# Three borders of a one-chip perceiver kernel: keys turned earlier, a weight group split in pieces, and a tail with an order of its own

## The chip, the cores and the metric

The kernel runs on the eight cores of one Trainium2 chip, each with an eighth of the batch (16 of 128 items, 512 rows of 256) and all the weights; the cores don't exchange anything. A time is the device time, in microseconds (us), of the slowest core. TensorE (PE) multiplies, VectorE (DVE), ScalarE (ACT) and GpSimd (POOL) work element by element, SyncE (SP) issues most of the DMAs. Engines run their own instruction lists in order and wait for each other on semaphores. Products accumulate in PSUM banks of 512 columns.

## The reference, cut to what matters

```
x = x + xattn(layernorm(x), ctx_512)     # 16 heads over 257 keys per item, keys and queries rotated
x = x + slots(layernorm(x))              # below
x = x + ffn(layernorm(x))                # routed experts, top 2 of 8, a shared one, gelu(x) @ core_w

def slots(hidden):
    q, k, v, s = heads of hidden @ Wq, @ Wk, @ Wv, clip(hidden @ Ws, -32, 32)
    z = cumlogsumexp(s, time); g = exp(z[t-1] - z[t]); p = exp(s - z)
    for each t: hk = hk * g_t + k_t p_t;   ok_t = q_t hk
    pv = softmax(ok)
    for each t: hv = hv * g_t + p_t v_t;   ov_t = pv_t hv
    o = rms_normalised(ov) * g_norm_weight * silu(hidden @ Wg)
    return o @ Wo
```

Sequences are 32 long, so four items fill a tile of 128 rows, and the recurrences are done as masked products.

## The kernel before, in words

`perceiver_block` runs four stages one after the other, with a barrier and a clearing of semaphores between them: `make_queries`, `attend`, `slot_attention`, `experts`.

**make_queries** folds the weights of the first attention and makes the rotated queries, two heads at a time, in steps t = -3 to 16. Near its end it keeps four quarters of `omap` (folded Wo) from PSUM; the last product (L327) belongs to step 15 and waits for the last rotation. GpSimd has rotated the first 12 of the 16 batches' keys by then.

**attend** goes over 32 units u, two (j = 0, 1) for each batch b. `over_units` calls `step(t, at)` for t = -5 to 35; `at(o)` is the unit t + o, so a unit passes through the steps: turn the batch's keys (at(5), L490), with a ScalarE copy of the high part (L550) and a VectorE subtraction for the low part (L650); scores (at(3), L500), peak (L627), exponentials (L567); scaling by the inverse sum (at(2), L644); transposed weights (at(0), L511), copied half by ScalarE (L555), half by VectorE (L632); context (at(-1), L526); after every fourth batch the projection (at(-3), L536). `keys_t` has two buffers, one per batch in turn. Meanwhile GpSimd rotates the last keys, waits for weight group 0 of the slot stage and for all small loads, scales the group's `wo` part by norm_w / 2, and splits the group, part by part, in a high and a low half (L589, L591: a rounded copy, and the rest). SyncE issues norm_w first, then the masks, group 0, the small loads and group 1.

**slot_attention** goes over 16 units: unit u uses weight group n = u // 4 and row tile i = u % 4; groups 1 to 3 are split during units of the group before. Steps run from t = -3 to 19. A unit's chain: slots and their sums (`s_ps`), first product (`first`), `ok`, its shift and softmax (`prob`, `prob_z`), second product, head product (`head_ps`), squares, `mean_sq`, `root` (GpSimd), scaled `heads`, their transposition (`qk_ps`) and split, projection (`out_ps`), addition to x. With group 3 a tile's x is complete: statistics, normalised row, transposition (`vg_ps`, L985), copy and Gelu on ScalarE (L1080, L1082), core product (L1018) and addition (L1219). In the last steps `mix` sums a table for the experts in `s_ps` (L866, L868). The order of all this is that of the `if at(...)` clauses in each engine's `step`, the same in the last steps as in the middle, with a few exceptions for the last unit.

**experts** starts with L1285 behind the barrier.

## Time and profile before

| | |
|---|---|
| median of 3 runs (all) | 451.8 us (451.15 to 454.0) |
| the profiled execution: time; span of its slowest core, 2 | 451.22 us; 449.3 us |
| spans of cores 0 to 7 | 444.3, 441.4, 449.3, 444.7, 444.8, 447.0, 446.6, 441.7 us |
| mean granted TensorE clock, cores 0 to 7 | 0.981, 0.981, 0.969, 0.973, 0.973, 0.965, 0.969, 0.981 |
| busy on core 2: PE, DVE, ACT, POOL | 89%, 62%, 47%, 37% |
| borders of the stages on core 2 | 96.6, 207.3, 398.2 us |

How to read it: each core's profile runs from its first to its last instruction; the execution's own time has 1.9 us around the longest span. The busy share is a mean over stages with different limits. The granted clock is TensorE's, as a share of 2.4 GHz; it is either full or half at a time (2.4 or 1.2 GHz), and a mean over a stretch lies between. In a timeline a row is a run of equal instructions of an engine with their start, duration and count; in brackets is how long the engine sat idle before it, and what released it. A table of stretches has in each row the stretch, its length, the busy time of each engine (with its count of instructions), the granted clock, the DMA engines' share and GB/s.

### The profile page before, as it was taken

What the parts mean: (1) busy time and instruction counts of PE and PEld (TensorE: products, weight loads), DVE (VectorE), ACT (ScalarE), POOL (GpSimd) and SP (SyncE); (2) the same over time, 40 slices, a digit from 0 to 9 for tenths busy, and PEclk for the clock granted to TensorE, in tenths of its full rate; (3) what the DMA queues carried; (4) which work ended last, traced back from release to release, by engine and by line L of the source; (5) the groups of instructions that cost most, each with busy time, mean ns of one, the idle gap of its engine ahead of it and who ended that gap; (6) DMA issues with size and microseconds to landing.
All of it is one profiled execution on the core that took longest, in us unless ns stands there. A gap on an engine that the chain in (4) does not pass through costs nothing. (4 is left out here: it accounts for less than half of the span.)

```text
span 449.3 us, 11218 instructions; the slowest of 8 cores (441.4 to 449.3 us)
## 1 busy us (share of the span) xinstructions
PE 398.5 (89%) x4389; PEld 296.0 (66%) x4389; DVE 279.9 (62%) x642; ACT 212.8 (47%) x590; POOL 167.4 (37%) x168
## 2 busy tenths in 40 slices
PE   0899899959799989978999989999999976979996
PEld 1554444437566766747777878888888855747985
DVE  3256876728996868652476676777777677425242
ACT  2343343337554646452446555566555645126331
POOL 1076687641950020000364574455554442120000
PEclk9999999987969999999999999999999999969999
DMA  7936100028300000004200230041003000000001
GB/s 194 294 99 207 35 3 1 1 57 267 131 3 1 0 1 3 1 0 128 85 1 4 86 128 3 4 134 41 3 1 126 3 2 3 0 1 1 1 1 47
DMA packets 6311, 23.62 MB, mean 53 GB/s; under 512 B 2175, under 2 KB 3892, under 8 KB 5236
## 3 DMA queue, kind: packets, MB, share of 16 engines
q1 hardware_dynamic: 5972, 22.84, 16.5%
q8 instruction: 35, 0.57, 0.5%
q14 instruction: 16, 0.13, 0.1%
q10 hardware_dynamic: 288, 0.08, 0.1%
HBM read 22.39 MB, written 0.52 MB: 51 GB/s over the span
## 5 line engine op out<-in xcount | busy, mean ns | idle before, releaser
L827 POOL TENSOR_TENSOR group_low<-staging,group_high 128x512 fp32r<-128x512 f32 (+1 forms) x18 | 33.4, 1868 | 36.2 <-ACT group_high L1099 36.2
L567 ACT ACTIVATE a_weights<-a_score_ps,a_peak 128x257 f32<-128x257 f32 x64 | 29.5, 468 | 8.7 <-DVE a_peak L627 8.6
L511 PE MATMUL a_weight_ps<-ident,a_weights 128*86 128x128 f32 x192 | 29.0, 290 | 5.0 <-DVE a_weights_t L632 5.0
L300 PE MATMUL q_big_ps<-q_q_full,staging 128*96 128x512 f32 x64 | 30.4, 597 | 2.8 <-ACT q_q_full L212 1.5
L379 DVE TENSOR_TENSOR q_straight<-q_big_ps,q_crossed 96x512 f32<-96x512 f32 x32 | 20.5, 680 | 19.4 <-POOL q_crossed L250 19.3
L70 PE MATMUL s_vg_ps<-group_low,rows_high 128*128 128x512 f32 x64 | 28.1, 439 | 1.7 <-ACT s_values L1065 1.7
L250 POOL TENSOR_TENSOR q_crossed<-q_crossed,sin_q 96x1024 f32<-96x1024 f32 x10 | 23.5, 2356 | 15.7 <-ACT q_crossed L222 15.7
L644 DVE TENSOR_SCALAR a_weights<-a_weights,a_inverse 128x257 f32<-128x257 f32 x64 | 27.5, 473 | 1.1
L1201 DVE RECIPROCAL s_inv_z<-s_s_ps 128x256 f32<-128x256 f32 x16 | 28.0, 1748 | 0.0
L627 DVE TENSOR_REDUCE a_peak<-a_score_ps 128x2 f32<-128x514 f32 x32 | 22.0, 687 | 9.2 <-PE a_score_ps L500 9.1
L511 PEld LDWEIGHTS a_weight_ps<-ident,a_weights 128*86 128x86 f32 x192 | 20.4, 128 | 10.9 <-issue 8.9
L1193 DVE SCALAR_TENSOR_TENSOR s_heads<-s_head_ps,s_root,s_gate 128x128 f32<-128x128 f32 x64 | 18.0, 345 | 14.0 <-POOL s_root L805 14.0
L1030 ACT ACTIVATE s_prob<-s_ok 128x256 f32<-128x256 f32 x16 | 6.7, 417 | 42.0 <-DVE s_ok L1160 42.0
L555 ACT ACTIVATE a_weights_t<-a_weight_ps 86x384 f32<-86x384 f32 x32 | 15.6, 487 | 21.8 <-PE a_weight_ps L511 21.8
L526 PE MATMUL a_context_ps<-a_weights_t,keys 86*64 86x256 f32 x192 | 24.8, 394 | 0.7 <-ACT a_weights_t L555 0.7
L364 DVE TENSOR_TENSOR q_big_ps<-q_big_ps,cos_q 96x1024 f32<-96x1024 f32 x16 | 19.6, 1224 | 9.2 <-ACT q_crossed L222 8.9
L72 PE MATMUL s_vg_ps<-group_high,rows_high 128*128 128x512 f32 x64 | 25.2, 394 | 0.0
L71 PE MATMUL s_vg_ps<-group_high,rows_low 128*128 128x512 f32 x64 | 25.2, 393 | 0.0
L1315 PEld LDWEIGHTS e_y_ps<-staging,e_hidden 128*128 128x128 f32 x168 | 21.6, 191 | 3.4 <-ACT e_hidden L1357 1.7
L1357 ACT ACTIVATE e_hidden<-e_hidden_ps,e_b 128x512 f32<-128x512 f32 x21 | 14.3, 687 | 19.7 <-PE e_hidden_ps L72 19.7
L1315 PE MATMUL e_y_ps<-staging,e_hidden 128*128 128x128 f32 x168 | 22.4, 277 | 0.9 <-ACT e_hidden L1357 0.8
L598 POOL TENSOR_TENSOR rstd<-moments,minus_half 128x1 f32<-128x1 f32 x3 | 1.7, 561 | 56.7 <-DVE moments L661 56.7
(253 smaller groups left out, 1146.3 us busy)
## 6 DMA issues: line engine op xcount, KB each, us to landing
staging<-in_slot_w SPq DMA_DIRECT2D x4, 2304.0 KB, 10.3
staging<-in_wq SPq DMA_DIRECT2D x4, 512.0 KB, 7.2
fold_w<-in_xwo_t SPq DMA_DIRECT2D x1, 2048.0 KB, 9.9
staging<-in_ffn_a SPq DMA_DIRECT2D x1, 1856.0 KB, 9.7
staging<-in_wkq SPq DMA_DIRECT2D x4, 384.0 KB, 7.3
staging<-in_ffn_b SPq DMA_DIRECT2D x1, 1344.0 KB, 7.2
staging<-in_ctx SPq DMA_DIRECT2D x2, 576.0 KB, 13.6
fold_w<-in_fold SPq DMA_DIRECT2D x1, 1024.0 KB, 10.5
```

The source lines that it names most:

```text
L70: pe.matmul(out, high, moving_low, start=start, stop=False, **options)
L71: pe.matmul(out, low, moving_high, start=False, stop=False, **options)
L72: return pe.matmul(out, high, moving_high, start=False, stop=stop, **options)
L250: pool.tensor_tensor(crossed[h % 2][:, :, :, :], crossed[h % 2][:, :, :, :], over_batches(rotation["sin_q"][:, :, :]), ALU.mult).then_inc( ...
L300: last = pe.matmul(big_ps[h % 2][0:QC, c, :], wkq_raw[k % 2][:, j, c * QC:(c + 1) * QC], q_full[h % 2][:, :], start=True, stop=True)
L511: last = pe.transpose(weight_ps[0:LN, e, c * P:(c + 1) * P], weights[u % NW][:, e, c * LN:(c + 1) * LN], ident[:, :])
L526: last = pe.matmul(context_ps[e * CD:(e + 1) * CD, 0:NJ * P], keys[:, b, c, :], weights_t[b % 2][:, e, c, :, :].rearrange("p j r -> p (j r ...
L567: last = act.activation(weights[u % NW][:, e, 0:L], score_ps[u % 2][:, e, 0:L], ACT.Exp, bias=peak[:, u % NW, e:e + 1], accum_out=total[:, ...
L644: last = dve.tensor_scalar(weights[u % NW][:, e, 0:L], weights[u % NW][:, e, 0:L], inverse[:, u % NW, e:e + 1], None, ALU.mult)
L827: pool.tensor_tensor(low, part_of(staging[m % 2], part), high.bitcast(F32), ALU.subtract).then_inc(low_ready[part], 1)
L1201: dve.reciprocal(inv_z[u % 2][:, :], s_ps[:, 256:256 + GM]).then_inc(s["inv_z_ready"], 1)
L1315: last = pe.matmul(y[:, k * FL:(k + 1) * FL], hidden[n % 3][:, k * P:(k + 1) * P], w2[:, n, :], start=opens[n] and k == 0, stop=closes[n], ...
```

## The change

Three edits at three borders.

1. **Keys.** The keys of batches 0 and 1 are turned in step 15 of make_queries, in the banks q_ps[0] and q_ps[1], and split there by ScalarE and VectorE; `keys_t` is handed to attend, whose steps start at t = -3, and whose counts of turned keys are lower by `TURNED` = 2.
2. **Pieces.** GpSimd no longer splits weight group 0. In attend's steps 5 to 22 ScalarE copies one piece of 256 columns (of 4608) at the end of its step, and VectorE subtracts it in the next step, between the peak and the weights copy. The factor norm_w / 2 of the `wo` pieces is applied by both, from `half_norm`, which VectorE makes ahead of its first step, behind a wait for norm_w's load.
3. **Tail.** The loop of slot_attention ends at t = 14. What was done in steps 15 to 19 is written out as one list for each engine. The mixing chunks are spread over five places; the head product of unit 14 goes to `vg_ps` and its heads are transposed in `slot_ps`; unit 15's heads are split into the free high and low halves of weight group 0's buffers, which group 2 shares (`split[0]`); the final rows are transposed in a pair bank; `square_sum`, `eps_sum`, `mean_sq` and `root` get two buffers.

```diff
-def make_queries(..., queries, keys, raw, ...
+def make_queries(..., queries, keys, keys_t, raw, ...
+        turns_at = {H - 1: (0, 1)}
...
@@ make_queries, ScalarE @@
+                for b in turns_at.get(t, ()):
+                    act.wait_ge(s["keys_turned"], b + 1)
+                    act.activation(keys_t[b][:, 0, :], q_ps[b][:, 0:LC * LN], ACT.Copy).then_inc(s["keys_high_ready"], 1)
...
@@ make_queries, TensorE, ahead of the product of step 15 @@
+                for b in turns_at.get(t, ()):
+                    pe.wait_ge(s["quarter_kept"], 2)
+                    pe.wait_ge(s["keys_ready"], 1)
+                    for c in range(LC):
+                        for e in range(2):
+                            last = pe.matmul(q_ps[b][e * CD:(e + 1) * CD, c * LN:(c + 1) * LN], keys[:, b, c, :], ident[0:LN, 0:LN], start=True, stop=True)
+                    last.then_inc(s["keys_turned"], 1)
...
@@ attend @@
-            for t in range(-5, units + 4):
+            for t in range(-3, units + 4):
+        PIECE = 256
+        first_piece_at = 5
...
-                if at(5) and at(5)[1] == 0:
+                if at(5) and at(5)[1] == 0 and at(5)[0] >= TURNED:
...
@@ attend, ScalarE, end of the step @@
+                n = piece_at(t)
+                if n is not None:
+                    if n == 0:
+                        act.wait_ge(group_loaded[0], 16)
+                    if n * PIECE == wo_from:
+                        act.wait_ge(s["half_norm_ready"], 1)
+                    scale = half_norm[:, 0:1] if n * PIECE >= wo_from else 1.0
+                    act.activation(columns_of(split[0], n), columns_of(staging[0], n), ACT.Copy, scale=scale).then_inc(s["piece_high_ready"], 1)
...
@@ attend, GpSimd @@
-            pool.wait_ge(group_loaded[0], 16)
             pool.wait_ge(s["others_loaded"], everything)
-            pool.tensor_scalar(wo, wo, norm_w[:, 0:1], 0.5, ALU.mult, ALU.mult).then_inc(s["wo_scaled"], 1)
-            for n, part in enumerate(PARTS):
-                pool.tensor_copy(high, part_of(staging[0], part)).then_inc(s["part_high_ready"], 1)
-                pool.tensor_tensor(low, part_of(staging[0], part), high.bitcast(F32), ALU.subtract)
...
@@ attend, VectorE, ahead of the steps @@
             last.then_inc(s["padded"], 1)
+            dve.wait_ge(s["norm_loaded"], 16)
+            dve.tensor_scalar(half_norm[:, :], norm_w[:, :], 0.5, None, ALU.mult).then_inc(s["half_norm_ready"], 1)
+            dve.wait_ge(s["half_norm_ready"], 1)
...
@@ attend, VectorE, between peak and weights copy @@
+                n = piece_at(t - 1)
+                if n is not None:
+                    dve.wait_ge(s["piece_high_ready"], n + 1)
+                    if n * PIECE >= wo_from:
+                        dve.scalar_tensor_tensor(low, whole, half_norm[:, 0:1], high, ALU.mult, ALU.subtract)
+                    else:
+                        dve.tensor_tensor(low, whole, high, ALU.subtract)
...
@@ slot_attention @@
-            for t in range(-3, units + 4):
+            for t in range(-3, units - 1):
+        LAST = units - 1
+        def head_bank(u):
+            return vg_ps if u == LAST - 1 else head_ps
+        def turned_bank(u):
+            return slot_ps if u == LAST - 1 else qk_ps
...
@@ GpSimd, the tail @@
+            over_z(LAST - 1)
+            pool.wait_ge(group_loaded[1], 32)
+            pool.tensor_scalar(staging[1][:, 0:FL], staging[1][:, 0:FL], 0.1, None, ALU.mult).then_inc(s["w2_scaled"], 1)
+            root_of(LAST - 2)
+            over_z(LAST)
+            tile_root(0)
+            root_of(LAST - 1)
+            root_of(LAST)
+            for i in range(1, NT):
+                tile_root(i)
...
+            def head_product(u):
+                pe.wait_ge(s["second_ready"], u + 1)
+                pe.wait_ge(s["v_ready"], u + 1)
+                if u == LAST - 1:
+                    pe.wait_ge(s["gate_ready"], units)
+                else:
+                    until(pe, s["heads_ready"], u if u < LAST else u - 1)
...
+            def turn_final(i):
+                pe.wait_ge(s["new_rows_ready"], i + 1)
+                pe.wait_ge(s["second_ready"], units)
+                until(pe, s["rows_t_ready"], i)
...
@@ TensorE, the tail @@
+            head_product(LAST - 2)
+            slot_sums(LAST)
+            first_product(LAST)
+            turn_slots(LAST)
+            project(LAST - 3)
+            pe.wait_ge(s["prob_t_ready"], LAST - 1)
+            ok_product(LAST)
+            pe.wait_ge(s["ok_ready"], units)
+            turn_prob(LAST - 1)
+            mix(0, 4)
+            second_product(LAST - 1)
+            mix(4, 7)
+            head_product(LAST - 1)
+            pe.wait_ge(s["prob_t_ready"], LAST)
+            turn_prob(LAST)
+            pe.wait_ge(s["heads_low_ready"], LAST - 2)
+            turn_heads(LAST - 2)
+            second_product(LAST)
+            mix(7, 10)
+            head_product(LAST)
+            mix(10, 14)
+            project(LAST - 2)
+            turn_final(0)
+            mix(14, NCH)
+            pe.wait_ge(s["prob_t_ready"], units)
+            turn_heads(LAST - 1)
+            core_product(0)
+            pe.wait_ge(s["heads_low_ready"], LAST - 1)
+            turn_heads(LAST)
+            turn_final(1)
+            project(LAST - 1)
+            core_product(1)
+            project(LAST)
+            turn_final(2)
+            core_product(2)
+            turn_final(3)
...
@@ ScalarE, the tail @@
+            exp_prob(LAST - 1)
+            keep_slots_t(LAST)
+            square(LAST - 2)
+            keep_prob_t(LAST - 1)
+            exp_prob(LAST)
+            keep_prob_t(LAST)
+            keep_heads(LAST - 2)
+            square(LAST - 1)
+            square(LAST)
+            keep_final(0)
+            keep_heads(LAST - 1)
+            keep_heads(LAST)
+            for i in range(1, NT):
+                keep_final(i)
...
@@ VectorE, the tail @@
+            shift(LAST - 1)
+            eps_of(LAST - 2)
+            mask_first(LAST)
+            invert_z(LAST)
+            mean_of(LAST - 2)
+            sum_prob(LAST - 1)
+            shift(LAST)
+            mask_second(LAST - 1)
+            scale_heads(LAST - 2)
+            sum_prob(LAST)
+            eps_of(LAST - 1)
+            add_out(LAST - 3)
+            mask_second(LAST)
+            moments_of(0)
+            low_heads(LAST - 2)
+            mean_of(LAST - 1)
+            final_row(0)
+            eps_of(LAST)
+            mean_of(LAST)
+            scale_heads(LAST - 1)
+            add_out(LAST - 2)
+            scale_heads(LAST)
+            low_heads(LAST - 1)
+            moments_of(1)
+            low_heads(LAST)
+            final_row(1)
+            add_core(0)
+            add_out(LAST - 1)
+            moments_of(2)
+            final_row(2)
+            add_core(1)
+            add_out(LAST)
+            moments_of(3)
+            add_core(2)
+            final_row(3)
```

The named steps (`exp_prob`, `keep_heads`, `scale_heads` and so on) hold the instructions that stood in the `if at(...)` clauses before.

## Rows read from the trace of the kernel before

**Rows 1.** Timeline, TensorE, core 2, turns of keys: start us, us, instruction [idle before <- releaser].

```profile
111.55 0.61 PE L490 MATMUL a_turn_ps<-ident,keys 86*64 86x86 f32 x12
...
131.78 0.61 PE L490 MATMUL a_turn_ps<-ident,keys 86*64 86x86 f32 x12
...
145.86 0.62 PE L490 MATMUL a_turn_ps<-ident,keys 86*64 86x86 f32 x12
...
150.66 0.62 PE L490 MATMUL a_turn_ps<-ident,keys 86*64 86x86 f32 x12
```

**Rows 2.** Stretches, core 2: length, busy PE PEld DVE ACT POOL, PEclk, DMA, GB/s.

```profile
111.55:131.78 20.23, 17.10 (x146) 12.01 (x144) 19.35 (x33) 10.27 (x37) 17.66 (x14) 0.83 0.22 90
146.40:151.20 4.80, 4.62 (x50) 3.40 (x48) 4.02 (x12) 3.49 (x13) 0.00 (x0) 1.00 0.00 0
```

**Rows 3.** The timeline, GpSimd (POOL) and VectorE (DVE), core 2, in the first stretch.

```profile
120.18 2.36 POOL L591 TENSOR_TENSOR group_low<-staging,group_high 128x1024 fp32r<-128x1024 f32 x1
...
120.37 3.36 DVE L644 TENSOR_SCALAR a_weights<-a_weights,a_inverse 128x257 f32<-128x257 f32 x2
```

**Rows 4.** The timeline, TensorE, core 1 (first two) and core 4 (last two).

```profile
111.66 0.61 PE L490 MATMUL a_turn_ps<-ident,keys 86*64 86x86 f32 x12
...
134.38 2.83 PE L536 MATMUL a_turn_ps<-omap,a_context 128*128 128x256 f32 x12 [0.17 <-DVE a_keys_t L650]
...
109.56 0.61 PE L490 MATMUL a_turn_ps<-ident,keys 86*64 86x86 f32 x12
...
136.40 3.72 PE L536 MATMUL a_turn_ps<-omap,a_context 128*128 128x256 f32 x16
```

**Rows 5.** Timeline at the key attention's start, core 2; last, a DMA's us to landing.

```profile
96.60 0.33 SPq L454 DMA_DIRECT2D a_norm_w<-in_norm_w  x1
96.88 1.13 PE L490 MATMUL a_turn_ps<-ident,keys 86*64 86x86 f32 x12 [2.66 <-DVE a_weights L619]
100.08 0.58 PE L500 MATMUL a_score_ps<-a_keys_t,queries_low 64*128 64x258 f32 x2
101.13 0.69 DVE L627 TENSOR_REDUCE a_peak<-a_score_ps 128x2 f32<-128x514 f32 x1 [2.17 <-PE a_score_ps L500]
...
s_norm_w<-in_norm_w SPq DMA_DIRECT2D x1, 0.5 KB, 3.1
```

**Rows 6.** Table of stretches, core 2: the slot stage's tail and the experts' start.

```profile
364.56:396.96 32.40, 24.81 (x354) 18.93 (x354) 19.67 (x57) 11.39 (x42) 8.70 (x11) 0.95 0.01 2
398.20:405.46 7.26, 7.26 (x24) 4.83 (x25) 0.69 (x1) 1.32 (x2) 2.33 (x1) 0.59 0.02 3
```

**Rows 7.** The timeline, TensorE, core 2: mixing chunks, projection 15, final rows.

```profile
381.51 3.35 PE L868 MATMUL s_s_ps<-staging,e_spread 128*10 128x128 f32 x20
...
386.63 2.35 PE L868 MATMUL s_s_ps<-staging,e_spread 128*10 128x128 f32 x20
...
391.07 0.36 PE L70 MATMUL s_out_ps<-group_low,s_heads_high 128*128 128x256 f32 x1 [0.59 <-issue]
...
392.57 0.38 PE L985 MATMUL s_vg_ps<-ident,s_rows 128*128 128x128 f32 x2
...
395.20 0.44 PE L985 MATMUL s_vg_ps<-ident,s_rows 128*128 128x128 f32 x2 [1.38 <-DVE s_rows L1165]
```

**Rows 8.** The timeline of one batch of the key attention, core 2.

```profile
146.21 0.38 ACT L574 ACTIVATE a_context<-a_context_ps 128x256 f32<-128x256 f32 x1
147.07 0.69 DVE L627 TENSOR_REDUCE a_peak<-a_score_ps 128x2 f32<-128x514 f32 x1 [0.62 <-PE a_score_ps L500]
...
148.55 0.83 PE L511 MATMUL a_weight_ps<-ident,a_weights 128*86 128x128 f32 x6 [0.18 <-DVE a_weights_t L632]
...
149.05 0.42 DVE L650 TENSOR_TENSOR a_keys_t<-a_turn_ps,a_keys_t 128x258 fp32r<-128x258 f32 x1
```

**Rows 9.** The timeline, TensorE, core 2: last product of the query stage.

```profile
92.28 1.94 PE L327 MATMUL q_query_ps<-q_straight,q_gmap 96*64 96x512 f32 x8 [1.28 <-DVE q_straight L379]
```

**Rows 10.** The timeline, VectorE, core 2: the last addition of the slot stage.

```profile
396.54 0.42 DVE L1219 TENSOR_TENSOR x_sb<-s_pair_ps,x_sb 128x256 f32<-128x256 f32 x1 [1.40 <-PE s_pair_ps L1018]
```

More of the change, by code:

```diff
@@ L680, with part_of_columns @@
 PARTS, GROUP_COLUMNS = group_parts()
+def part_of_columns(name):
+    return PARTS[name][0]
 def part_of(ap, name):
@@ new lines, in turn_slots, with project @@
+            def turn_slots(u):
+                until(pe, s["ok_ready"], u)
+                for j in range(2):
+                    last = pe.transpose(slot_ps[:, j * P:(j + 1) * P], slots[u % 2][:, j * P:(j + 1) * P], ident[:, :])
+                last.then_inc(s["slots_turned"], 1)
+            def project(u):
+                pe.wait_ge(s["heads_high_ready"], u + 1)
+                pe.wait_ge(s["heads_low_ready"], u + 1)
+                until(pe, s["added"], u)
+                if u % NT == 0:
+                    weights_ready("wo", u // NT)
+                for h in range(GH):
+                    last = split_product(pe, out_ps[:, 0:D], [half[:, h, :] for half in split_heads(u)], weight("wo", u // NT, h, slice(0, D)), h == 0, h == GH - 1)
+                last.then_inc(s["projected"], 1)
@@ new lines, in core_product @@
+            def core_product(i):
+                pe.wait_ge(group_loaded[0], 32)
+                pe.wait_ge(s["gelu_x_ready"], i + 1)
+                pe.wait_ge(s["second_ready"], units)
+                if i == 1:
+                    pe.wait_ge(s["heads_ready"], LAST)
+                if i == 2:
+                    pe.wait_ge(s["core_added"], 1)
+                for c in range(DC):
+                    last = pe.matmul(core_ps[i], gelu_x[:, c, i * P:(i + 1) * P], core_w[:, c, :], start=c == 0, stop=c == DC - 1)
+                last.then_inc(s["core_done"], 1)
@@ L1002, in step @@
                     until(pe, s["prob_t_ready"], u)
-                    for h in range(GH):
-                        for mine in of_batch:
-                            last = pe.matmul(slot_ps[mine, 256 + h * M:256 + (h + 1) * M], first[mine, h % 2, h // 2, :],
-                                             slots[u % 2][mine, h * M:(h + 1) * M], start=True, stop=True)
-                    last.then_inc(s["ok_done"], 1)
-                if at(-1) and at(-1)[0] < units - 1:
-                    second_product(at(-1)[0])
@@ L1482, in perceiver_block @@
                 keys = sb("keys", [LN, B, LC, CD], F32, one)
+                keys_t = [sb(f"keys_t{n}", [P, 2, LC * LN], F32R, one) for n in range(2)]
                 rotation = {n: sb(n, shape, F32, one) for n, shape in ROTATIONS.items()}
```

449 lines of the change are left out of this document (226 added, 223 removed).

## The prediction

> **What bounds the kernel now.** I read the page's first line and its slices, then the timeline at the three borders that the diff touches, then tables of stretches. The spans of the cores (the table of times) differ by 8 us and no engine bounds the whole, so each edit is priced in its own stretch, on the slowest core, 2.
>
> The key attention has a clean rhythm: where GpSimd is silent, the keys of successive batches are turned 4.80 us apart [rows 1], TensorE is busy for 4.62 of the 4.80 and VectorE for 4.02 [rows 2]. From batch 4's turn (111.55) to batch 7's (131.78) three periods take 20.23 us instead of 14.40: **5.83 us too many**. What differs is GpSimd, busy for 17.66 of 20.23 us [rows 2], all but the last 0.8 us of it with splitting weight group 0. The reader is to see who holds whom in [rows 3]: two scalings of weights, each about 0.35 us in the clean rhythm, take 3.36 us together and end when GpSimd's 2.36 us subtraction does. TensorE then waits, and its clock falls, to a mean of 0.83 in the stretch against 1.00 [rows 2]. Cores 1 and 4 bracket this: from batch 4's turn to the first projection they take 22.72 and 26.84 us [rows 4], where four clean periods make 19.2: 3.5 and 7.6 too many. On core 1 every turn and projection there is at full speed, so 3.5 is the bare stall; the rest elsewhere came with the half-speed clock.
>
> At the stage's entry TensorE turns two batches' keys, with a round trip through ScalarE and VectorE after each, before the first scores: 96.88 to 100.08 [rows 5]. The slot stage's tail, from the head product of unit 13 at 364.56 to 396.96, holds 24.81 us of TensorE work in 32.40 [rows 6], 7.59 idle. Part of the work is slow: ten mixing chunks take 3.35 us where the other ten take 2.35 [rows 7]; the next stage, too, starts at a clock of 0.59 on this core [rows 6], which the change doesn't touch.
>
> **The change part by part**, against the profiled execution's own 451.22 us.
>
> *Split taken off GpSimd.* All of it goes, and with it the 5.83 us. **-5.8**; ends 3.5 and 7.6 (cores 1 and 4). I take core 2's value, as the slowest core sets the time.
>
> *18 pieces on ScalarE and VectorE*, one in each of the steps 5 to 22: a 128x256 copy on ScalarE (nearest row 0.38) and a 128x256 subtraction on VectorE (nearest row 0.42, about 0.35 from start to start) [rows 8]. VectorE's 4.02 of 4.80 plus two pieces is 4.7 to 4.9: the slack is about used up. The place decides. In the odd step the piece stands between the peak reduction and the copy of the transposed weights, on which TensorE already waits (0.18 us before the transposition at 148.55 [rows 8]). VectorE is free again 0.60 us after the peak's start; in the old order the copy begins 0.18 after that, so a piece of 0.35 delays it by about 0.15. In the even step TensorE doesn't wait for the copy, and the 0.62 us pause ahead of the odd peak [rows 8] takes up the piece. So 9 batches x 0.15 = **+1.4**. Ends: 0 (hidden) and 18 x 0.42 = 7.6 (all on the path). I take the low part because each step has a pause beside its piece. The ScalarE copy closes its step; behind it on ScalarE waits the key copy, which is wanted two steps later. The group's landing is covered: in the old order GpSimd was reading it at 112, before step 5.
>
> *First two batches' keys in the query stage.* 24 small matmuls, two copies, two subtractions, placed where TensorE waits 1.28 us for the last rotation [rows 9]; twelve take 0.6 at full clock [rows 1] and 1.13 at half [rows 5], so all take 1.2 to 2.3, and the copies and subtractions lie in pauses of their engines. **+0.1**, ends 0 and 1.0. The attention stage then starts with scores, 3.2 us earlier. But the change also puts a wait ahead of VectorE's first reduction: half_norm needs norm_w, issued at 96.60. That landing isn't shown; the same 0.5 KB one stage later took 3.1 us [rows 5]. So VectorE is free at 96.60 + 3.1 + 0.25 = 99.95, and the first peak moves from 101.13 [rows 5] to 99.95 only: **-1.2**. Behind that wait stand all of the stage's VectorE instructions; ScalarE's exponentials and TensorE's third scores wait for them. Ends: -3.2 (landing hidden) and 0 (the gain lies in a half-clock stretch, whose end may not move with it).
>
> The Trainium skill, DMA: Bandwidth & Descriptors, section Anatomy of one DMA, puts a transfer's fixed part at about 2.0 us; by that page the peak would come 1.1 us earlier still and the sum be about 442.8. The trace's 3.1 us is used, as it is the same transfer from the same queue.
>
> *The tail's own order.* I walked the four new lists against each other: each instruction starts when its engine and its releaser are done, with its duration in the old tail. TensorE is nearly gapless at first: mixing chunks lie in waits, and unit 14's head product goes to the free vg bank without waiting for unit 13's scaling. Against that, VectorE's list puts the scaling of unit 13 behind mask_second(14), 2.5 us later than before, and its projection ends at 378.5 instead of 375.3. Then follow: turn of final row 0 to 378.8; ScalarE copies it (0.4), loads the Gelu table (1.3) and applies it (0.4), to 381.0; only then it may copy unit 14's heads, to 381.6; low half to 382.5; turn of unit 15's heads to 383.1. Unit 15's copy and low half end at 384.4, and VectorE's list has final row 1 behind them. TensorE's list has turn_final(1) ahead of project(14), so it stands idle from 383.1 to 384.8. Then turn 0.3, projection 1.5 (391.07 to 392.57 [rows 7]), core product 1.0, projection 1.5: 389.1, against 392.6. Turn 0.3, copy and Gelu 0.8, core product 1.0, add 0.4, final row 0.4: turn_final(3) at 392.2 (was 395.20 [rows 7]); copy, Gelu and the mix copy end at 393.5, against the old last add's end at 396.96 [rows 10]. **-3.4**, at full clock. From 380.8 to 384.8 the walk has about 2.5 us of idle TensorE. In the old tail the clock had fallen by 381.5 behind a run of short pauses, and the mixing paid 1.0 us [rows 7]. I add **+1.0** for one such fall; ends 0 and 3 (two projections at half speed, each as much again).
>
> Sum: 451.2 - 5.8 + 1.4 + 0.1 - 1.2 - 3.4 + 1.0 = 443.3. The profiled run lies 0.6 below the median 451.8, so the forecast for a median is **443.9 us**.
>
> **The rivals.**
> (a) *The clock rolls well.* Core 2 paid a slow mixing and a slow start of the experts (7.26 us at 0.59 [rows 6], at full clock about 3 less). If no core pays the second after the change, the slowest ends some 4 lower: **440**. Against: the pause at the barrier stays, and eight cores roll.
> (b) *The tail's order gives nothing*: the idle piece ahead of project(14) grows, or the late unit 13 isn't made good. Then +2.4: **446.3**. For it: that projection does come 3.2 us later; against: 7.59 us of idle were there to take.
> (c) *Each piece is paid in full*, as VectorE has only 0.78 us left per batch: +6.2, **450.1**. For it: the busy share [rows 2]; against: the 0.62 us pause [rows 8].
> (d) *The hand-off of pieces becomes the rhythm* (slower than before). VectorE's piece waits for ScalarE's, which stands last in its step behind the exponentials and, in even steps, the context copy; the weights copy, and TensorE behind it, wait in turn. The other terms gain 5.8 + 1.2 + 3.4 - 1.0 - 0.1 = 9.3, so it decides once a piece costs over 9.3 / 18 = 0.52 us. At 0.85 the time is 451.8 - 9.3 + 15.3 = **458**. Against: in the clean rhythm ScalarE's last exponential ends before VectorE's next peak, so the piece should be ready.
>
> **How the numbers follow.** Forecast 0.62, (a) 0.12, (b) 0.11, (c) 0.11, (d) 0.04. The first three lie below 447.3, faster by over 1%, which is about what a measurement of this kernel can tell from no change: 0.84, with 0.01 of (b) taken as over the line. (c) lies within 1%: 0.12 with that. (d) is 0.04. The range reaches from 438.5 (clock luck with the landing hidden) to 448.5 (the top of (b), or pieces half on the path with a clock fall); that leaves out most of (c) and (d).
>
> **What the changed profile would show.** Split: both scalings take 0.62 us together in every batch, no GpSimd work over 1 us beside them, clock 1.00 from about 108. Pieces: key turns 4.9 to 5.0 us apart in steps 5 to 22, 4.80 after; 5.2 or more speaks for (c), a VectorE wait for ScalarE's piece for (d). Entry: first scores at once, VectorE waiting for norm_w some 3 us. Tail: 29 to 30 us instead of 32.4, TensorE idle 1.7 us ahead of the turn of final row 1, and a clock below 1.00 in some stretch behind it. What would make it wrong: another slot rhythm between 210 and 364, which the diff leaves alone, or a clock that falls where I have it at full speed.

## The result, and the profile after

The changed kernel took **444.85 us** (runs 444.70, 444.76, 444.93 and 492.92) against 451.59 for the kernel before on the same chip: ratio 0.9863, 95% interval 0.9828 to 0.9898. In the fourth run four cores ran long at a lower clock; such runs count in the medians here and not in the ratios, which is why a median and its ratio can differ a little. Timed again on another chip it took 446.76 against 451.22, ratio 0.9887 (0.9852 to 0.9921). The forecast was 443.9 in 438.5 to 448.5, faster by over 1%, which the first interval bears out and the second doesn't wholly. The total held, in part by luck; of the steps, one didn't pay and one was paid back elsewhere.

The first lines of the page, the profiled execution of 444.76 us, slowest core 7:

```profile
span 443.0 us, 11250 instructions; the slowest of 8 cores (438.3 to 443.0 us)
PE 395.8 (89%) x4389; PEld 294.1 (66%) x4389; DVE 278.3 (63%) x661; ACT 218.5 (49%) x608; POOL 150.7 (34%) x155
PEclk9999999985999999999999999999999999969999
```

TensorE's clock has two low spots left, slices 9 and 10 (the start of the key attention) and slice 36 (the start of the experts). Both matter below.

To see where the time went, each execution is cut at four starts on every core: the issue of norm_w in the attention stage, the same in the slot stage, the head product of unit 13 (the tail), and the experts' first product. "Turn" is the time from the attention stage's start to the turn of batch 4's keys. Mean of eight cores of one profiled execution each, with the span's mean and greatest:

| kernel (stages in us) | turn | attention | slot to tail | tail | experts | span mean, greatest |
|---|---|---|---|---|---|---|
| before | 15.1 | 110.7 | 156.6 | 32.4 | 49.1 | 445.0, 449.3 |
| after | 15.3 | 106.9 | 156.9 | 30.7 | 50.7 | 441.1, 443.0 |
| keys only | 14.6 | 111.0 | 156.3 | 32.5 | 50.3 | 446.1, 448.7 |
| pieces only | 17.3 | 108.9 | 156.2 | 32.2 | 49.2 | 443.0, 446.7 |
| keys and pieces (no_tail) | 15.4 | 107.0 | 156.2 | 32.1 | 48.5 | 440.6, 442.0 |
| tail only | 14.7 | 112.0 | 156.8 | 31.2 | 50.8 | 446.9, 449.2 |
| entry_table | 14.8 | 106.5 | 156.8 | 30.8 | 50.7 | 440.6, 441.1 |
| entry_norm | 14.6 | 106.2 | 156.7 | 31.2 | 50.8 | 441.0, 442.9 |
| entry_both | 13.4 | 105.0 | 156.8 | 30.7 | 50.9 | 439.5, 441.8 |
| warm_tail | 15.2 | 106.8 | 156.8 | 32.0 | 48.3 | 440.0, 441.4 |
| warm_fit | 14.9 | 106.5 | 156.9 | 30.8 | 48.2 | 439.0, 440.8 |
| piece512 | 14.8 | 106.5 | 157.3 | 30.5 | 50.9 | 441.3, 442.7 |
| after_again | 15.2 | 107.1 | 156.7 | 30.8 | 50.8 | 441.9, 446.1 |
| all_mends | 14.2 | 105.8 | 156.7 | 30.8 | 48.5 | 438.6, 439.6 |

Before to after the attention stage gives 3.8 us, the tail 1.7, and the experts' stage takes 1.6 back. Slot to tail, which the diff hardly touches, varies between 155.8 and 158.0 from core to core in all kernels: differences of under about a microsecond there are no effect. Six kernels of the table (after, no_tail, warm_tail, warm_fit, piece512, after_again) have the same entry: their turns lie between 14.8 and 15.4 and their attention stages between 106.5 and 107.1, so differences of that size are no effect in these columns.

**Split.** The turns of batches 4 to 7 on core 2, for [rows 1], and the stretches for [rows 2]:

```profile
111.91 0.61 PE L517 MATMUL a_turn_ps<-ident,keys 86*64 86x86 f32 x12
116.71 0.61 PE L517 MATMUL a_turn_ps<-ident,keys 86*64 86x86 f32 x12
121.51 0.61 PE L517 MATMUL a_turn_ps<-ident,keys 86*64 86x86 f32 x12
126.46 0.61 PE L517 MATMUL a_turn_ps<-ident,keys 86*64 86x86 f32 x12
```
```profile
111.90:126.45 14.55, 13.84 (x146) 10.20 (x144) 12.51 (x35) 11.16 (x40) 0.72 (x1) 1.00 0.41 153
140.80:145.80 5.00, 4.66 (x52) 3.39 (x48) 4.64 (x14) 4.11 (x16) 0.00 (x0) 1.00 0.00 0
```

20.23 us have become 14.55, GpSimd's 17.66 are 0.72, the clock is 1.00. A batch with two pieces takes 4.95 to 5.01.

**Entry.** The timeline of core 7, for [rows 5]; "[4.71 <- ...]" is idle time and who ended it:

```profile
96.78 0.34 SPq L480 DMA_DIRECT2D a_norm_w<-in_norm_w  x1
...
98.76 0.15 DVE L648 TENSOR_SCALAR a_half_norm<-a_norm_w 128x1 f32<-128x1 f32 x1 [1.75 <-DMA a_norm_w<-in_norm_w]
98.95 1.29 DVE L656 TENSOR_REDUCE a_peak<-a_score_ps 128x2 f32<-128x514 f32 x2
...
99.72 1.28 ACT L594 ACT_TABLE_LOAD   x1 [4.71 <-DVE a_peak L656]
...
101.02 0.48 ACT L594 ACTIVATE a_weights<-a_score_ps,a_peak 128x257 f32<-128x257 f32 x1
...
102.09 0.58 PE L527 MATMUL a_score_ps<-keys_t,queries_low 64*128 64x258 f32 x2 [2.53 <-ACT a_weights L594]
```

The first peak stands 2.2 us after the issue of norm_w, where it stood 4.5 after it [rows 5]: more than forecast. But ScalarE used to load its table right behind the second key copy, while the scores ran, as core 2 of before shows:

```profile
100.19 0.39 ACT L550 ACTIVATE a_keys_t<-a_turn_ps 128x258 fp32r<-128x258 f32 x1 [1.69 <-PE a_turn_ps L490]
...
100.59 1.28 ACT L567 ACT_TABLE_LOAD   x1
```

That load ends at 101.87, and the peak, begun at 101.13, at 101.82 [rows 5]. In after ScalarE has nothing to do ahead of the first exponential, and the load of 1.28 us begins only when the peak is there. TensorE stands 2.53 us. The third scores, which wait for the first exponentials, still come sooner: 5.3 to 5.8 us after the stage's start on the eight cores, 5.8 to 6.7 in before. Then the clock, in stretches of 2.5 us from 5.0 us after the stage's start, first core 2 of before, then core 7 of after:

```profile
104.10:106.60 2.50, 2.50 (x18) 1.83 (x18) 2.24 (x7) 1.17 (x6) 0.00 (x0) 0.50 0.88 288
106.60:109.10 2.50, 2.50 (x30) 2.03 (x28) 2.28 (x7) 1.87 (x7) 0.00 (x0) 0.90 0.28 40
```
```profile
101.78:104.28 2.50, 2.19 (x14) 1.74 (x15) 2.17 (x5) 1.46 (x8) 1.55 (x2) 0.50 0.98 273
...
106.78:109.28 2.50, 2.50 (x16) 1.84 (x16) 1.34 (x4) 0.79 (x4) 0.00 (x0) 0.50 0.72 221
109.28:111.78 2.50, 2.50 (x18) 1.73 (x18) 2.37 (x8) 1.59 (x7) 0.00 (x0) 0.66 0.14 51
```

In before the clock goes from 1.2 to 2.4 GHz 9.4 to 10.7 us into the stage on six cores and at 14.3 to 14.4 on two; in after at 13.0 to 14.2 on seven and at 9.1 on one. Of the earlier start nothing is left by the turn of batch 4, which comes at 15.3 us, as before (15.1). Where the clock rises equally late in both (14.3 and 14.2 us), that turn comes at 16.2 in before and 15.7 in after; equally soon (9.4 and 9.1), at 13.9 and 13.8. So 0.1 to 0.5 us would be left at an equal clock, and the later rise takes them.

**Tail.** Core 7, TensorE and ScalarE, for [rows 7]; below it the experts' first product:

```profile
376.22 1.28 ACT L1184 ACT_TABLE_LOAD   x1
...
381.55 0.44 PE L995 MATMUL s_pair_ps<-ident,s_rows 128*128 128x128 f32 x2 [1.73 <-DVE s_rows L1292]
...
387.30 1.10 PE L1007 MATMUL s_pair_ps<-staging,gelu_x 128*128 128x256 f32 x4 [0.97 <-issue]
...
389.24 0.44 PE L995 MATMUL s_pair_ps<-ident,s_rows 128*128 128x128 f32 x2 [0.84 <-DVE s_rows L1292]
...
390.45 0.25 ACT L1258 ACTIVATE e_mix<-s_s_ps 10x128 f32<-10x128 f32 x1
...
391.92 3.75 PE L1487 MATMUL e_h_ps<-rows_t,staging 128*128 128x512 f32 x4 [2.25 <-PEq L1668]
```

From the head product of unit 13 (361.53) to the end of the mix copy (390.70) it takes 29.2 us, where the walk gave 28.9, and the idle piece ahead of final row 1's turn is 1.73 where it gave 1.7. What the walk didn't have is the last row: the experts' first product takes 3.75 us. Two cores, 4 and 6, take 31.5 and 31.7 us for the tail where the other six take 30.4. There the clock falls behind the idle piece of 1.7 us, where the prediction had put a fall. A stretch of core 4, whose tail began at 357.44, at half clock (0.50):

```profile
379.00:381.00 2.00, 2.00 (x9) 1.87 (x9) 0.53 (x2) 0.00 (x0) 0.00 (x0) 0.50 0.00 0
```

### The profile page after: what moved, and what is told of

It is laid out like the page before. It is cut to its first block and busy times, and to the rows that moved or that the text cites. A ratio compares the mean times of both kernels' runs of the same rounds, so it can differ in the third digit from the quotient of the medians.

```text
span 443.0 us, 11250 instructions; the slowest of 8 cores (438.3 to 443.0 us)
## 1 busy us (share of the span) xinstructions
PE 395.8 (89%) x4389; PEld 294.1 (66%) x4389; DVE 278.3 (63%) x661; ACT 218.5 (49%) x608; POOL 150.7 (34%) x155
## 5 line engine op out<-in xcount | busy, mean ns | idle before, releaser
L538 PE MATMUL a_weight_ps<-ident,a_weights 128*86 128x128 f32 x192 | 28.9, 290 | 5.1 <-DVE a_weights_t L669 5.1
L305 PE MATMUL q_big_ps<-q_q_full,staging 128*96 128x512 f32 x64 | 30.5, 599 | 2.9 <-ACT q_q_full L214 1.5
L255 POOL TENSOR_TENSOR q_crossed<-q_crossed,sin_q 96x1024 f32<-96x1024 f32 x10 | 23.6, 2360 | 16.2 <-ACT q_crossed L224 16.2
L582 ACT ACTIVATE a_weights_t<-a_weight_ps 86x384 f32<-86x384 f32 x32 | 15.6, 487 | 19.8 <-PE a_weight_ps L538 19.7
L1335 DVE SCALAR_TENSOR_TENSOR s_heads<-s_head_ps,s_root,s_gate 128x128 f32<-128x128 f32 x60 | 16.9, 344 | 13.4 <-POOL s_root L858 11.6
L1559 ACT ACTIVATE e_hidden<-e_hidden_ps,e_b 128x512 f32<-128x512 f32 x21 | 14.3, 687 | 19.6 <-PE e_hidden_ps L73 19.6
L858 POOL TENSOR_TENSOR s_root<-s_mean_sq,minus_half 128x4 f32<-128x4 f32 x16 | 16.2, 1012 | 15.9 <-DVE s_mean_sq L1321 15.8
## 6 DMA issues: line engine op xcount, KB each, us to landing
staging<-in_ctx SPq DMA_DIRECT2D x2, 576.0 KB, 15.1
```

The source lines that it names most:

```text
L255: pool.tensor_tensor(crossed[h % 2][:, :, :, :], crossed[h % 2][:, :, :, :], over_batches(rotation["sin_q"][:, :, :]), ALU.mult).then_inc( ...
L305: last = pe.matmul(big_ps[h % 2][0:QC, c, :], wkq_raw[k % 2][:, j, c * QC:(c + 1) * QC], q_full[h % 2][:, :], start=True, stop=True)
L538: last = pe.transpose(weight_ps[0:LN, e, c * P:(c + 1) * P], weights[u % NW][:, e, c * LN:(c + 1) * LN], ident[:, :])
```

## The experiments

**1. The parts.** Each is one of the two kernels with parts of the other.

```
keys_only    before + TURNED = 2, turns_at = {H - 1: (0, 1)}, range(-3, units + 4)
pieces_only  before + the pieces and half_norm; TURNED = 0, turns_at = {}, range(-5, ...)
tail_only    before + slot_attention of after
no_tail      after  + slot_attention of before
```

> The kernel before, with one part of the change: the first two batches' keys are turned at the end of the query stage and the attention stage begins two steps later; the split stays whole on GpSimd, the tail keeps the order of before. Theory (parts add up): the turns hide in the query stage, the first peak comes about 1 us sooner since no half_norm stands ahead of it, but ScalarE's table load of 1.28 us is no longer hidden behind the key copies, and the half-speed batches under GpSimd's split stay: 0 to -1.5 us, so 450 to 451.6. Rival (the forecast's entry term would have held without the norm wait and costs nothing in table load): -3 us or more, 448.5. Rival (the later busy start keeps the clock at half for longer): +1 us or more.

> The kernel before, with the weight group split in 18 pieces on ScalarE and VectorE and nothing else of the change. Theory: -5.6 us where the key turns of batches 4 to 7 were spread (20.2 to 14.6 us in the traces), +1.5 us for the pieces, and up to +1 us at the entry, as the low half of the first keys now stands behind half_norm on VectorE and that behind the landing of norm_w: 447.5 to 448.5 us. Rival (the pieces get in for nothing): 446 us. Rival (the whole gain of 5.6 us came with the keys part): 451 us or more.

> The kernel before, with the tail of the slot stage in the order of the change and nothing else. Theory: the tail is 2 to 3 us shorter on every core (30.4 in place of 32 to 33.6), but every core then starts the experts' stage at half clock (49.7 to 51.3 us in place of 48.1 on five cores); the slowest core of before, core 2, was cold there already, so that one keeps its gain: 448 to 449 us. Rival A (the order by itself is worth the 3.4 us of the forecast on the slowest core and the clock has nothing to do with it): experts' stage of 48.1 us on five cores as before. Rival B (the tail gives nothing in time): 451 us or more.

> The changed kernel with the tail of before: keys turned early and the split in pieces, the old order at the end of the slot stage. Theory (the new order's denser tail is paid back by a cold experts' stage): the tail takes 32 us again, the experts' stage is 48.1 us on most cores, and the slowest core stands within 1.5 us of the changed kernel: 444.5 to 446.5. Rival (the order is worth the 3.4 us of the forecast): 448 us or more.

One chip, before 451.21:

| kernel | us | ratio to before, 95% |
|---|---|---|
| keys_only | 450.82 | 0.9983 (0.9958 to 1.0008) |
| pieces_only | 448.52 | 0.9928 (0.9902 to 0.9953) |
| tail_only | 451.44 | 1.0000 (0.9976 to 1.0024) |
| no_tail | 444.44 | 0.9866 (0.9825 to 0.9907) |

The tail alone moves nothing, and the change without its tail is as fast as with it (ratio 0.9866 against 0.9863): two runs of opposite build say the same. My expectation for tail_only (448 to 449) missed, as it took the one long tail of core 2 for a lasting one; rival B stands. The other three times lie in the ranges expected or within 0.1 us of them.

Keys and pieces are worth more together (6.8 us) than apart (0.4 and 2.7). In the attention stage's mean they are worth 3.7 us together, 1.8 as pieces alone and -0.3 as keys alone. The reason for that part is in the entry of pieces_only, core 7:

```profile
98.19 0.39 ACT L577 ACTIVATE keys_t<-a_turn_ps 128x258 fp32r<-128x258 f32 x1 [3.28 <-PE a_turn_ps L517]
...
100.09 0.15 DVE L648 TENSOR_SCALAR a_half_norm<-a_norm_w 128x1 f32<-128x1 f32 x1 [3.20 <-DMA a_norm_w<-in_norm_w]
100.28 0.43 DVE L687 TENSOR_TENSOR keys_t<-a_turn_ps,keys_t 128x258 fp32r<-128x258 f32 x1
...
101.82 0.58 PE L527 MATMUL a_score_ps<-keys_t,queries_low 64*128 64x258 f32 x2
```

The low half of the first keys could begin at 98.6, and waits until 100.28 for norm_w, which it has no use for: VectorE's queue is in order and half_norm stands first. The first scores come 1.6 us later than in core 7 of before (100.24, at nearly the same stage start), and batch 4's turn 2.2 us later in the mean (17.3 against 15.1). Core 2 of the same execution is the control: there norm_w took 2.0 us in place of 3.1 to 3.6, and batch 4's turn comes at 14.9, as in before, where the other seven have 16.0 to 18.8. Turning the keys in the query stage takes them from behind that wait: next to the pieces it shortens the attention stage by 1.9 us in the mean. Without the pieces there is no such wait; the third scores then come 4.1 to 4.5 us after the stage's start (5.8 to 6.7 in before), batch 4's turn only 0.5 sooner, and the stage is no shorter.

The time falls by 4.1 us when the keys are added to the pieces, more than those 1.9, as the slowest core sets it. In the profiled executions that is core 5 of pieces_only (446.7), with the turn at 18.3 and an experts' stage of 51.0, and core 5 of no_tail (442.0), with 16.2 and 48.2. The turns differ by the entry. The experts' stages differ by the clock at their start, a border that neither edit touches; what decides it there isn't shown.

**2. The entry.** Two edits on the changed kernel, one at a time and together.

```
+ scrap = sb("scrap", [P, 2])
+ act.activation(scrap[:, :], minus_half[:, 0:2], ACT.Exp)      # entry_table
  act.wait_ge(s["padded"], 1)

- dve.wait_ge(s["norm_loaded"], 16); half_norm = norm_w / 2     # entry_norm: from ahead of
+ if t == 2: the same two                                       # the steps to behind the sixth peak
```

> The changed kernel, with one more instruction of ScalarE at the start of the attention stage (the exponential of two columns of a constant into a scrap tile, used by nobody), so that the table load of 1.28 us runs while the engine waits, and not behind the first peak. Theory (the exposed table load and the norm wait together took the entry's gain): the first exponential comes 1.2 us sooner behind the first peak and the third scores with it; -1.0 to -1.3 us, about 443.7. Rival (the stage starts at half clock and TensorE is behind then in any case): the table load is gone from the path, the key turn of batch 4 comes no sooner, 0 us.

> The changed kernel, with half_norm made behind the sixth peak on VectorE, in place of ahead of the first. Theory: norm_w landed 1.9 to 2.0 us after its issue and the first scores end at about 1.6 us, so only 0.3 to 0.6 us is won by itself: about 444.4. Rival (the norm wait is what holds the entry, as the forecast took it with 3.1 us): -1.2 us or more. Rival (the clock rises by the time of the stage, whatever TensorE does): 0.

> The changed kernel with both: the table loaded ahead and half_norm behind the sixth peak. Theory: -1.5 to -1.9 us against the changed kernel, so 443.0 to 443.3, and the key turn of batch 4 at 13.6 to 14.0 us of the stage in place of 15.6. Rival (half clock hides it): 0 to -0.5 us, key turn of batch 4 at 15 us or later.

They took 444.06, 444.78 and 444.18 us (ratios 0.9828, 0.9848, 0.9831, each known to 0.006 or 0.007): between them and against after's 0.9863 the times decide nothing, and the 1.5 to 1.9 us expected of entry_both don't show in them. The stages show more. entry_both, core 7:

```profile
96.46 1.28 ACT L571 ACT_TABLE_LOAD   x1 [1.77 <-PEq L1671]
...
97.55 1.33 DVE L655 TENSOR_REDUCE a_peak<-a_score_ps 128x2 f32<-128x514 f32 x2 [0.87 <-PE a_score_ps L528]
...
98.34 0.48 ACT L596 ACTIVATE a_weights<-a_score_ps,a_peak 128x257 f32<-128x257 f32 x1 [0.39 <-DVE a_peak L655]
...
99.42 0.58 PE L528 MATMUL a_score_ps<-keys_t,queries_low 64*128 64x258 f32 x2 [0.21 <-ACT a_weights L596]
```

The third scores come 3.0 us after the stage's start (5.3 in after; 4.0 and 4.5 with one mend), TensorE waits 0.21 us for them in place of 2.53. The turn of batch 4 follows by only 0.4 and 0.7 us with one mend (14.8 and 14.6, at the edge of what the same entry gives in other kernels), and by 1.9 with both (13.4). all_mends, below, has the same two and gives 1.1 (14.2). Against before, where 1.2 was forecast, that is 1.7 and 0.9. So two things held the entry back, a table load that had lost its cover and the norm wait, and it takes both mends to get about what was forecast.

Most of this comes through the clock. On this core it is at 0.83 in the stretch from 10.0 to 12.5 us of the stage, where after is at 0.50. In entry_both it rises at 6.6 to 12.5 us on six cores, whose turns come at 12.5 to 13.6, and at 13.0 and 13.8 on two, whose turns come at 14.5 and 14.9. At an equally late rise after has 15.1 to 15.6, so that 0.6 to 0.7 us are the entry's own; whether the earlier scores also cause the earlier rise isn't shown.

**3. The end of the tail.** Idle products on TensorE, into the head bank that nobody reads any more; n = 3, 3, 4 in warm_tail, 2, 2, 2 in warm_fit.

```
+ def fill(n):
+     for k in range(n):
+         pe.matmul(head_ps[:, 0:256], ident[:, :], staging[1][:, FL:FL + 256], start=True, stop=True)
  turn_final(2)
+ fill(n)
  core_product(2)
+ fill(n)
  turn_final(3)
+ fill(n)
```

> The changed kernel with ten idle products of 256 columns on TensorE (into a bank that nobody reads any more): three ahead of the third core product, three ahead of the last turn, four behind it. Theory (TensorE's pauses in the last 6 us of the new tail make the clock fall, and the cold start of the experts' stage pays the tail's gain back): the granted clock is 1.00 at the experts' start, that stage takes 48.1 to 48.5 us in place of 49.7 to 51.3, the tail stays at 30.4 to 30.9; -1.5 to -2.5 us, about 442.6. Rival (the clock falls for another reason, as the turn of stages itself): experts' stage as it was, 0 to +0.5 us. Rival (the products get in the tail's way): tail 31.5 us or longer, and slower.

> The changed kernel with six idle products in place of the ten of the run before: two ahead of the third core product, two ahead of the last turn, two behind it. In that run one took 0.43 us, so that three lasted 1.30 us where the pauses were 0.97 and 0.84 us; two last 0.86. Theory (it is the pauses that let the clock fall, and fillers of their size cost nothing): tail 30.4 to 30.7 us, experts' stage 48.1 to 48.7 us; 2 to 2.5 us less than the changed kernel on the same chip. Rival (1.1 us more of busy time is what kept the clock, so that what the fillers give at the experts' start they cost in the tail): either the tail at 31.5 or the experts' stage at 49.6 or more, within 1 us of the changed kernel.

warm_tail: 444.96 us, its runs far apart (442.22 to 447.09), where about 442.6 was expected. The experts' stage is 48.2 to 48.7 us on every core, but the tail 31.4 to 32.7: three of these products last 1.30 us, longer than the pauses of 0.97 and 0.84. So the first theory holds for the clock, and the second rival for the tail. warm_fit: tail 30.4 on five cores and 31.5 to 31.6 on the three where the clock fell in mid-tail, as without the products; experts 48.2 to 48.5. Its time is 445.27 us against 446.76 for the changed kernel beside it, 1.5 less where 2 to 2.5 were expected. The table of stretches, the last 4 us of the slot stage and the first 10 of the experts', core 7 of before, of after and of warm_fit:

```profile
389.50:393.50 4.00, 1.31 (x6) 0.86 (x6) 1.08 (x3) 0.96 (x3) 0.54 (x1) 1.00 0.00 0
393.50:403.50 10.00, 9.47 (x52) 7.19 (x52) 2.67 (x12) 5.86 (x8) 2.35 (x1) 1.00 0.01 2
```
```profile
387.92:391.92 4.00, 0.92 (x5) 0.30 (x4) 0.74 (x2) 0.95 (x3) 0.08 (x2) 0.87 0.00 0
391.92:401.92 10.00, 9.92 (x39) 6.88 (x40) 1.26 (x4) 3.08 (x5) 2.33 (x1) 0.71 0.01 2
```
```profile
386.26:390.26 4.00, 2.62 (x13) 1.72 (x12) 0.74 (x2) 0.96 (x3) 0.08 (x2) 1.00 0.00 0
390.26:400.26 10.00, 9.47 (x52) 7.17 (x52) 2.71 (x12) 5.90 (x8) 2.34 (x1) 1.00 0.01 2
```

In after TensorE is busy for 0.92 of the last 4 us, in before for 1.31; in after the clock falls there, on every core, and the next stage starts at half speed. With six idle products it doesn't fall. Over all profiled executions: with the old tail 19 of 32 cores run the experts' first product at full clock (1.95 us; before 5, keys_only 2, pieces_only 5, no_tail 7), with the new one none of 56 (seven kernels), with the new one and idle products all 24 (three kernels). The same first product of the experts, core 7 of before and core 4 of warm_fit, against 3.75 us in after:

```profile
393.55 1.95 PE L1285 MATMUL e_h_ps<-rows_t,staging 128*128 128x512 f32 x4 [1.70 <-PEq L1466]
```
```profile
389.67 1.03 PE L992 MATMUL s_head_ps<-staging,ident 128*128 128x256 f32 x4
392.08 1.96 PE L1494 MATMUL e_h_ps<-rows_t,staging 128*128 128x512 f32 x4 [1.38 <-PEq L1675]
```

The cause of the tail's missing gain is shown by its removal, on the stages; by time alone it isn't, as the 1.5 us lie within the two intervals below: the new order packs TensorE's work early and leaves its last 6 us thin (busy for 1.9 us there on every core, against 2.9 in before), and the clock that this loses costs the experts 50.7 - 48.2 = 2.5 us a core. The old tail lost it too on some cores, so that against before the loss is 1.6, about the 1.7 that the tail wins.

**4. The size of a piece.** `PIECE = 256` became 512: 9 pieces in place of 18.

> The changed kernel with the weight group in 9 pieces of 512 columns in place of 18 of 256: half as many steps with a piece, each about 0.3 us longer on VectorE and ScalarE. VectorE is busy for 4.64 of 5.00 us in a batch with two pieces of 256, 2.3 us in a unit, and would be at 2.65 us. Theory (a step waits for VectorE once its slack is used up, so a long piece costs its overhang): 9 units at 2.65 to 2.75 us against 2.40 without a piece is 2.3 to 3.2 us, where the 18 of 256 cost 1.6; +0.7 to +1.6 us against the changed kernel. Rival (what a piece costs is its start and its wait, not its length): nine cost half, -0.8 us.

447.22 us, the changed kernel beside it 446.76: no difference. Turns of keys in steps with two pieces each, core 0:

```profile
135.24 0.67 PE L517 MATMUL a_turn_ps<-ident,keys 86*64 86x86 f32 x12 [0.61 <-DVE x_sb L691]
140.51 0.62 PE L517 MATMUL a_turn_ps<-ident,keys 86*64 86x86 f32 x12
145.79 0.62 PE L517 MATMUL a_turn_ps<-ident,keys 86*64 86x86 f32 x12
```

5.27 us a batch, and 4.80 once the nine are done, where pieces of 256 give 4.95 to 5.01. Two long pieces cost 0.47, two short ones 0.15 to 0.20. Over the whole set, and with the periods of piece512 behind its last piece as the measure of a period without one, nine long pieces cost 1.85 us and eighteen short ones 1.84: on core 0 the turns that bracket both sets are 55.7 us apart in each kernel. Neither theory held (2.3 to 3.2 us for the nine; half the cost): what is paid goes with the columns split, and it makes no difference in how many pieces they come.

**5. Everything together.** all_mends is the changed kernel with all three mends: the six idle products and the two edits of the entry; after_again is the changed kernel beside it.

> The changed kernel as it is, once more, beside the next three on one chip, so that they are compared with it and not across chips: 444 to 445.5 us; tail 30.4 to 31.7 us and experts' stage 49.6 to 51.3 us on every core.

> The same six products, and the two mends of the entry (table loaded ahead, half_norm behind the sixth peak). Theory (gains of different stages add): attention stage 104.5 to 106.5, tail 30.4 to 30.7, experts' stage 48.1 to 48.7; 3.5 to 5 us less than the changed kernel, 440 to 441.5 us. Rival (one of the stages gives it back through the clock, as the experts' stage did with the tail): within 2 us of the changed kernel.

| kernel | us | runs | ratio to before, 95% |
|---|---|---|---|
| after_again | 446.76 | 444.49 to 448.08 | 0.9887 (0.9852 to 0.9921) |
| warm_fit | 445.27 | 442.55 to 445.55, and 458.75 | 0.9852 (0.9822 to 0.9882) |
| all_mends | 442.25 | 441.41 to 442.97 | 0.9798 (0.9773 to 0.9823) |

all_mends beats both kernels: 1.0% less than after, whose runs and its own don't overlap, and 2.0% less than before. That is 4.5 us less than after_again, within the 3.5 to 5 expected, though both came out above their absolute forecasts (444 to 445.5, and 440 to 441.5). The stages add up: experts 48.5 in place of 50.8, attention 105.8 in place of 107.1 (entry_both had 105.0), and the mean span is 3.4 us shorter. Of the parts only warm_fit was timed beside it, so what the entry's mends give is known from the stages.

The slowest core has a reason of its own. It is core 3 of after_again, whose span of 446.1 set the time:

```profile
101.41 0.15 DVE L648 TENSOR_SCALAR a_half_norm<-a_norm_w 128x1 f32<-128x1 f32 x1 [4.69 <-DMA a_norm_w<-in_norm_w]
...
102.38 1.28 ACT L594 ACT_TABLE_LOAD   x1 [7.64 <-DVE a_peak L656]
```

Here norm_w took 4.9 us, in the same kernel in which it took 1.9 to 2.4 on the other cores and in the first execution. The first peak stands 5.1 us after the stage's start in place of 2.2, the first 15 us of the stage run at a clock of 0.52, and batch 4's turn comes at 18.9 us. So the wait that the change puts ahead of the first peak costs little in most entries, and about 3 us and a late clock when the load is slow. With half_norm behind the sixth peak it costs nothing: core 3 of entry_both had a load of 3.1 us and the turn at 12.9. Core 1 of after_again had a turn at 17.3 with a load of 2.2 us; that one is the clock's, and its cause stays open. The mended kernel's cores lie between 436.1 and 439.6.

## Why the prediction held as a total, and where it failed

Core 2, the forecast's core, went from 449.3 to 441.9: -7.4, where the steps summed to -7.9. That the two are so close is luck in part: the entry came out 1.85 us worse than its term, and against that this core had no clock fall in the tail (1.0 had been added for one), and two stretches on which nothing was staked, ahead of the attention stage and from the slot stage to the tail, gave 0.6. After the change core 2 is no longer the slowest; core 7 is. Step by step:

- **Split off GpSimd, -5.8.** Right: three periods of 20.23 us became 14.55, of which 0.15 is already a piece. The rows of two scalings beside one GpSimd subtraction [rows 3] carried it, though I read them too strictly: the pair ends at 123.73, the subtraction at 122.54. It is the first scaling alone (2.32 us, to 122.69) that ends with it; the second took 1.12 beside GpSimd's next copy.
- **18 pieces, +1.4.** Right: 0.15 in those three periods and 1.55 from batch 7's turn to the stage's end (75.50 us to 77.06), so +1.7. The place between peak and copy was read rightly; rivals (c) and (d) are out.
- **Keys in the query stage, +0.1.** Right: 24 matmuls in 1.11 us, after which TensorE waits 0.22 in place of 1.28 [rows 9].
- **Entry, -1.2. This step failed**: +0.65 on core 2, +0.2 in the mean. norm_w landed in 1.9 to 2.0 us on seven cores and 2.4 on core 2, not 3.1, so the peak came even sooner. The Trainium skill's page DMA: Bandwidth & Descriptors gives about 2.0 us as a transfer's fixed part (section Anatomy of one DMA, measured on transfers issued by GpSimd; this one is issued by SyncE); these cores agree with it, and it was nearer than the row that I used. But the load took 3.1 to 3.6 us on seven cores of pieces_only and 4.9 on one of after_again, so no one figure would do. The trace of before could have warned of it: the load that I took the 3.1 from, one stage later, took 2.3 to 5.3 us over its eight cores. (The 442.8 of that paragraph is the forecast of 443.9 less 1.1, not the sum of 443.3.) What I left out was ScalarE: I moved the key copies off its list and didn't ask what had hidden behind them, so that a table load of 1.28 us stood in the path at no price. The end that I named for this term (0, as the gain lies in a half-clock stretch) is about where it came out, on core 2 beyond it.
- **Tail, -3.4.** The walk held to 0.3 us, but it was set against the wrong end. Core 2's old tail of 33.6 us had a clock fall in it ([rows 7], 3.35 us against 2.35); the other seven took 32.0 to 32.5, six of them with a fall that came earlier, within 14.4 us of the tail's start, and cost 0.5 at most. Six of eight cores now take 30.4 and two 31.5 to 31.7, so the order is worth 1.7, not 3.4. For core 2, where the fall was part of the sum, it gave 3.2.
- **One clock fall, +1.0.** Right in place and size on two cores, 4 and 6, where it cost 1.1 and 1.3 us; core 2 and five more didn't have it. What the term missed is a second fall, on all eight cores, in the last 2 us of the tail. It is paid in the experts' stage, +1.6 in the mean and +2.9 on core 7. The sum took that stage as untouched, since it started at half clock on core 2 already (51.1). Core 7, 48.2 and nearly the fastest before, became the slowest: 441.7 to 443.0.
- **Rivals.** (a), no core pays a start of the experts at half clock, is what after doesn't do and warm_fit does, though at 445.27 us and not at 440. (b), the tail gives nothing, was given 0.11 and priced at 446.3; it is what happened to the time (tail_only and no_tail), by a way that it didn't name. (c) and (d) are answered above. The total came out near 443.9 because core 2 lost little by the clock and the other cores had room.

Not settled: what lets a core's clock rise early or late in the entry. In one execution of after the first 15 us of the stage range from 0.54 to 0.77 over the cores.

## What to carry to other kernels

Price an edit on all cores, not on the slowest one: its long stretch may hold an accident that the edit neither causes nor cures. When an instruction is moved away, ask on each engine what stood in its shadow; here a table load of 1.28 us came into the open, and one idle exponential of two columns ahead of the first wait hid it again. Put the wait for a small load where its result is first used: at the head of an engine's list it holds up everything behind it, and the same load took anything from 1.9 to 4.9 us. A tail that is packed tighter can end with thinner work on TensorE; look at the clock in which the next stage starts. Here a few idle products of the pauses' size cost nothing on the stages and gave 2.5 us back at the next one's start.

## What the runs showed of the hardware

- Where the table load of 1.28 us falls depends on what stands before it. In before and in pieces_only it begins 0.02 us behind the key copy, ahead of the peak that the exponential waits for (100.59, the peak's end at 101.82). In after, where ScalarE has done nothing in this stage yet, it begins only with the peak (4.71 us of idle, then the load at 99.72). Why isn't settled. The next instruction starts 0.01 to 0.02 us behind the load. The Trainium skill, ScalarE: Activation LUTs, section What ACT_TABLE_LOAD costs, gives 1283 ns for it, which this trace agrees with; the 1380 ns of drain that it adds for a switch is not seen here.
- The clock at the start of the experts is no fixed effect of the border between two blocks. With the old tail (TensorE busy for 1.31 us of the last 4, then a pause of 1.7 us) 19 of 32 cores ran the experts' first product at 2.4 GHz, two to seven of the eight by execution; with the new one (0.92, then 2.25) none of 56; with idle products (2.6 to 2.8, then 1.2 to 1.4) all 24. The busy time and the pause change together in these runs, so that they aren't told apart.
- The same 0.5 KB load, on the same line and queue, took 1.9 to 2.4 us on most cores, 3.1 to 3.6 on seven cores of pieces_only, 3.1 and 3.8 on one core each of entry_both and entry_table, and 4.9 on one core of the changed kernel's second profiled execution.
